# Routed row kernel: the last eight tiles' SiLU results as stationary operand of products onto the selected sums

## The chip, the cores and the metric

The kernel runs on the eight cores of one Trainium2 chip. Every core runs the same program on its own inputs; no core waits for another. The time is the device time of the slowest core, in microseconds. The engines of a core are TensorE (PE; its weight loads are listed apart as PEld), VectorE (DVE), ScalarE (ACT), GpSimd (POOL) and SyncE (SP), which issues most of the DMAs.

## What is computed

The reference normalises x, and adds to it an attention-like scan with an output projection and a mixture-of-experts block. What the change touches is the routed part of that block, which lands in one row of the output per core:

```python
scores = softmax(xf @ w_gate.T); ...            # top 2 of 8 experts, in the best groups
flat_idx = topk_idx.reshape(-1)                 # values 0..7, also used as row numbers
routed_in = xf[flat_idx] * weights.reshape(-1, 1)
h = silu(_grouped_mm(routed_in, w1, counts)) * _grouped_mm(routed_in, w3, counts)
out = shared.at[flat_idx].add(_grouped_mm(h, w2, counts))
```

The rows that are gathered and added to are only the first eight. Core c therefore sums, over all 8192 tokens that picked c, silu(weight * a[expert group]) times weight * b[expert group], where a and b are its one row times w1 and w3. The sum over tokens is taken first, and w2 is applied to the result.

## The kernel before

The 8192 tokens are 64 tiles of 128. For each tile DVE writes `ws`: 128 tokens by 32 columns, in which the token's weight stands in the column of its expert group, once as the high part (columns 0 to 7 and 16 to 23) and once as the low rest (8 to 15). `weights(q)` makes it for a quarter of the tiles: `hot` is the 0/1 choice of the group, times `row_wh` (L810) and `row_wl` (L814). PE transposes `ws` (`weight_transposes`, L1078), and DVE copies it back (`copy_weights`, L819).

The closing part goes in eight groups n of eight tiles. `gather(n)` (L1094) multiplies the transposed weights with `a_blk` and leaves weight * a for eight tiles, 128 by 1024, in one of two pairs of PSUM banks. ACT applies SiLU to it into `s_rows` (L469); the eighth group in two halves of 512, each with its own signal `row_act_ready`. `reduce(n)` (L1109) multiplies each tile's `ws`, 128 tokens by 32 columns as the stationary operand, with its SiLU rows, 128 tokens by 128, as the moving one, and accumulates onto `p_acc`. The output partitions are four slots of 32, so that four tiles go to four column groups of PE. It signals `reduced`. PE's loop runs `gather(n + 2)` before `reduce(n)`.

Then DVE waits for all eight groups, copies `p_acc` to `acc_sb` (L845) and signals `acc_ready`. On PE stand meanwhile two products of ones that feed nothing (`keep_clock(2)`, L948). L1133 multiplies `acc_sb` with `sel`, a 0/1 matrix of 128 by 8, which adds up the four slots and the high and low parts: `p_h`, 128 by 8. DVE multiplies with `b_f` (L847), PE keeps its clock with two more products (L1134) and then applies w2 to the eight columns in four column groups (`quarters`, L1059, called in L1138; 64 load-and-matmul pairs). DVE adds the row's other parts (L850), and SP stores it (L280). On DVE's queue `copy_weights(3)` is followed by `add_o(3)` (L523, twice) and `add_d(3)` (L531), which finish the last quarter of the core's own output; SP stores that quarter when `add_d(3)` is done (L278).

All order is written out by hand with semaphores; each engine runs its own instructions in the order of the text. f32 products are issued as two pairs of a weight load and a matmul each.

Of the kernel before, what the change touches and what calls it, by code (L numbers as in the profile page):

```python
# [4 lines left out]
P = 128  # L5
# [10 lines left out]
CT = CHUNK // P  # L16
NTT = TOKENS // P
E, GRP, HID = 8, 4, 128
QTR = DIM // 4
SLOT = 32  # L20
# [16 lines left out]
ROW_BUFS = 4  # L37
# [11 lines left out]
def build(nc, x_t, x_own, x_row, small, w_up, w_down, w_o, w1, w2, w3, identity, consts, out_own, out_row):  # L49
    f32, f32r, bf16, i32 = mybir.dt.float32, mybir.dt.float32r, mybir.dt.bfloat16, mybir.dt.int32  # L50
    ALU = mybir.AluOpType
    ACT = mybir.ActivationFunctionType
    AX = mybir.AxisListType
    V, G, A, T = nc.vector, nc.gpsimd, nc.scalar, nc.tensor
# [8 lines left out]
    with ctx:  # L63
        def sb(name, shape, dt=f32):
            return ctx.enter_context(nc.sbuf_tensor(name, shape, dt))

        def sem(name):
            return ctx.enter_context(nc.semaphore(name))
# [8 lines left out]
        s_rows = xt[:, 0, 2 * CHUNK:4 * CHUNK].rearrange("p (u n) -> p u n", u=ROW_BUFS)  # L77
# [32 lines left out]
        sel = cst[:, C_SEL:C_SEL + E]  # L110
# [60 lines left out]
        row_w = sb("row_w", [P, NTT])  # L171
# [4 lines left out]
        hot = sb("hot", [P, CT, E])  # L176

        ws = sb("ws", [P, NTT, SLOT])
# [9 lines left out]
        b_f = sb("b_f", [P, E])  # L188
        a_blk = sb("a_blk", [P, 2, HID], f32r)
        acc_sb = sb("acc_sb", [P, HID])  # L190

        pairs = [ctx.enter_context(nc.psum_tensor("pair%d" % i, [P, 1024], f32)) for i in range(4)]
        bank = [pairs[i // 2][:, (i % 2) * 512:(i % 2 + 1) * 512] for i in range(8)]
# [9 lines left out]
        p_a, p_y, p_acc = bank[7][:, 0:HID], bank[1][:, 0:QTR], bank[1][:, P:P + HID]  # L203
# [3 lines left out]
        p_h = bank[0][:, 0:E]  # L207
# [35 lines left out]
        ws_step, ws_ready, ws_tr = sem("ws_step"), sem("ws_ready"), sem("ws_tr")  # L243
        ws_sb = sem("ws_sb")
        gathered, row_act_ready, reduced = sem("gathered"), sem("row_act_ready"), sem("reduced")
        acc_ready, h_sum, h_row_ready, routed, row_done = (
            sem(n) for n in ("acc_ready", "h_sum", "h_row_ready", "routed", "row_done"))

# [223 lines left out]
        def _(dve):  # L472
# [40 lines left out]
            def add_d_parts(at):  # L513
                dve.wait_ge(d_drained, at.stop // OT)
                dve.wait_ge(o_added, 1 + at.start // 4)
                V.tensor_tensor(own[:, at, :], own[:, at, :], d_part_sb[:, at, :], ALU.add).then_inc(y_ready, 1)

            def add_o(i):
                dve.wait_ge(o_ready, i + 1)
                for t in range(OT):  # L520
                    n = OT * i + t
                    at = (TT * (n % 2)) + n // 2
                    last = V.scalar_tensor_tensor(own[:, n, :], o_bank[:, t * DIM:(t + 1) * DIM], rms[:, at:at + 1],  # L523
                                                  own[:, n, :], ALU.mult, ALU.add)
                last.then_inc(o_added, 1)

            def add_d(i):
                dve.wait_ge(d_ready, i + 1)
                dve.wait_ge(o_added, 3)
                y = own[:, OT * i:OT * i + OT, :]  # L530
                V.tensor_tensor(y, y, d_bank.rearrange("p (t d) -> p t d", t=OT), ALU.add).then_inc(y_ready, 1)  # L531
# [285 lines left out]
            def copy_weights(q):  # L817
                dve.wait_ge(ws_tr, q + 1)
                V.tensor_copy(ws_t[q], p_wst).then_inc(ws_sb, 1)  # L819
# [18 lines left out]
            weights(3)  # L838
            add_d_parts(slice(4, 6))
            copy_weights(3)  # L840
            add_o(3)
            add_d(3)

            dve.wait_ge(reduced, NTT // 8)
            V.tensor_copy(acc_sb[:, :], p_acc).then_inc(acc_ready, 1)  # L845
            dve.wait_ge(h_sum, 1)
            V.tensor_tensor(h_row, p_h, b_f[:, :], ALU.mult).then_inc(h_row_ready, 1)  # L847
# [5 lines left out]
        def _(pe):  # L853
# [82 lines left out]
            def d_part(i, tiles=range(OT)):  # L936
                pe.wait_ge(h_ready, 2 * (i // 2) + 2)
                if i:
                    pe.wait_ge(d_drained, i)
                at = OT * (i % 2)  # L940
                last = out_products(d_bank, lambda t, k: gated[:, i // 2, k, (at + t) * P:(at + t + 1) * P], wdn, tiles)
                if OT - 1 in tiles:
                    last.then_inc(d_ready, 1)

            def keep_clock(n):

                for _ in range(n):
                    T.matmul(bank[6][:, 0:P], ones[:, :], ones[:, :], start=True, stop=True)  # L948
# [4 lines left out]
            for k in range(KC):  # L953
                last = T.matmul(p_wg, avg[:, :], wg[:, k, :], start=(k == 0), stop=(k == KC - 1))
# [27 lines left out]
            for k in range(KC):  # L982
                last = T.transpose(p_row[:, k * E:k * E + E], row_n[:, k * P:(k + 1) * P], ident[0:E, 0:E])
# [30 lines left out]
            for k in range(KC):  # L1014
                for c in range(4):
                    last = T.matmul(p_s[SLOT * c:SLOT * c + SLOT, :], row_x[:, k, :], wup[:, k, c * P:(c + 1) * P],
                                    start=(k == 0), stop=(k == KC - 1))
# [15 lines left out]
            for k in range(KC):  # L1033
                for c in range(4):
                    w = (w1_sb, w3_sb)[c // 2]
                    last = T.matmul(p_ab[SLOT * c:SLOT * c + SLOT, :], row_x[:, k, :],  # L1036
                                    w[:, k, 4 * (c % 2):4 * (c % 2) + 4, :].rearrange("p g h -> p (g h)"),
                                    start=(k == 0), stop=(k == KC - 1))
# [4 lines left out]
            for g in range(4):  # L1043
                last = T.transpose(p_ab_t[:, g * P:(g + 1) * P], ab_sb[:, g * P:(g + 1) * P], ident)
# [3 lines left out]
            for q in range(NCH):  # L1048
                last = T.matmul(p_count, ones_b[:, :], picked[:, CT * q:CT * q + CT, :].rearrange("p t e -> p (t e)"),
                                start=(q == 0), stop=(q == NCH - 1))  # L1050
# [6 lines left out]
            def quarters(w, weights, start, stop):  # L1057
                for c in range(4):
                    last = T.matmul(p_y[SLOT * c:SLOT * c + w.shape[1], :], w, weights[:, c * QTR:(c + 1) * QTR],  # L1059
                                    start=start, stop=stop)  # L1060
                return last
# [5 lines left out]
            for k in range(KC):  # L1067
                last = quarters(row_en[:, k, :], wo[:, k, :], False, k == KC - 1)
# [3 lines left out]
            def weight_transposes(q):  # L1072
                pe.wait_ge(ws_ready, 2 * q + 2)
                if q:
                    pe.wait_ge(ws_sb, q)
                for j in range(4):
                    t = CT * q + 4 * j
                    last = T.transpose(p_wst[:, j * P:(j + 1) * P],  # L1078
                                       ws[:, t:t + 4, :].rearrange("p t r -> p (t r)"), ident)
                last.then_inc(ws_tr, 1)  # L1080

            def gather(n):

                q = n // 2
                pe.wait_ge(ws_sb, q + 1)
                if n == 0:
                    pe.wait_ge(a_ready, 4)
                if n >= 2:
                    pe.wait_ge(row_act_ready, n - 1)
                for j in range(2):  # L1090
                    at = (2 * n + j) % 4
                    for u in range(2):
                        rows_u = slice(2 * SLOT * u, 2 * SLOT * u + 2 * SLOT)
                        last = T.matmul(z[n % 2][:, u * TILE + j * DIM:u * TILE + (j + 1) * DIM],  # L1094
                                        ws_t[q][rows_u, at * P:(at + 1) * P],
                                        a_blk[rows_u, :, :].rearrange("p t h -> p (t h)"), start=True, stop=True)
                last.then_inc(gathered, 1)

            def reduce(n):

                pe.wait_ge(row_act_ready, n + 1)
                if n == 0:
                    pe.wait_ge(row_added, 1)
                for at in range(8):
                    if n == NTT // 8 - 1 and at == 4:
                        pe.wait_ge(row_act_ready, n + 2)
                    c = at % 4
                    j = 4 * (at % 4 // 2) + 2 * (at // 4) + at % 2
                    last = T.matmul(p_acc[SLOT * c:SLOT * c + SLOT, :], ws[:, 8 * n + j, :],  # L1109
                                    s_rows[:, n % ROW_BUFS, at * HID:(at + 1) * HID],  # L1110
                                    start=(n == 0 and at < 4), stop=(n == NTT // 8 - 1 and at >= 4))
                last.then_inc(reduced, 1)

            weight_transposes(0)
            o_part(3, [0])
# [2 lines left out]
            o_part(3, [1])  # L1118
            weight_transposes(1)
            d_part(3, [0])  # L1120
            for n in range(NTT // 8):
                if n + 2 < NTT // 8:
                    gather(n + 2)
                if n == 0:
                    d_part(3, [1])
                if n in (0, 2):
                    weight_transposes(n // 2 + 2)
                reduce(n)

            pe.wait_ge(ws_sb, NCH)  # L1130
            keep_clock(2)
            pe.wait_ge(acc_ready, 1)
            T.matmul(p_h, acc_sb[:, :], sel, start=True, stop=True).then_inc(h_sum, 1)  # L1133
            keep_clock(2)  # L1134
            pe.wait_ge(w2_in, 16)
            pe.wait_ge(h_row_ready, 1)
            for g in range(E):
                last = quarters(h_row[:, g:g + 1], w2_sb[:, g, :], g == 0, g == E - 1)  # L1138
# [85 lines left out]
```

## Time and profile before

| | us |
|---|---|
| median of 3 runs | 78.15 (78.11 to 78.59) |
| the profiled execution | 78.31 |
| its span on the slowest core, 3 | 76.5 |
| spans of the eight cores | 75.4 to 76.5 |
| PE busy in it | 71.2 |
| DVE busy | 59.2 |
| ACT busy | 47.6 |

The span runs from the first to the last instruction of one core; the execution holds something around it. Busy times of an engine are averages over stages that have different limits; what the change is worth is read from the stage that it is in. In the timeline, instructions of one kind that follow each other are merged: "0.53 ... x4" is from the start of the first to the end of the last, so that with the length d of one the step from start to start is (0.53 - d) / 3. PEld is the loading of stationary operands, which can run beside matmuls. In a shape such as "128*32 128x128" the first pair is the stationary operand and the second the moving one.

### The profile page before, as it was taken

Reading aid. Unit: us, or ns where it says so; the run is one execution under the profiler, and the core shown is the slowest. Engines: PE = TensorE matmul, PEld = TensorE weight load, DVE = VectorE, ACT = ScalarE, POOL = GpSimd, SP = SyncE. Lnnn points to the kernel's source line nnn. Section 1 sums busy time; section 2 is a strip of 40 time slices with the busy share of each in tenths; the row PEclk is TensorE's granted clock in tenths of the full one; section 3 lists DMA queues with packets and bytes.
Section 4 is the critical chain, followed back from the end, with each engine's and each line's share of the span. In section 5 each row is a group of like instructions: output and inputs, shape, how many; then the busy total and the mean of one; then the engine's idle time right before and its main releaser. Section 6 shows DMA issues by size and latency. Waiting matters only on the chain.

```text
span 76.5 us, 1901 instructions; the slowest of 8 cores (75.4 to 76.5 us)
## 1 busy us (share of the span) xinstructions
PE 71.2 (93%) x744; PEld 46.1 (60%) x744; DVE 59.2 (77%) x197; ACT 47.6 (62%) x69; POOL 9.7 (13%) x30
## 2 busy tenths in 40 slices
PE   3999896999999999999999999999799999999970
PEld 3999742636553453534453887358486777767750
DVE  2076767899999588699999999999989998982210
ACT  0296655399992959949493759835546644769200
POOL 6017227400000003500000200000700000000000
PEclk9999999999999999999999999999999999999999
DMA  1899999999999899830999894000000024032100
GB/s 13 248 195 276 319 305 276 306 353 351 381 304 347 308 317 349 291 116 11 302 246 296 233 385 173 17 0 0 0 9 4 0 102 172 0 137 107 39 9 1
DMA packets 4681, 13.96 MB, mean 182 GB/s; under 512 B 568, under 2 KB 832, under 8 KB 4544
## 3 DMA queue, kind: packets, MB, share of 16 engines
q1 hardware_dynamic: 4216, 13.63, 55.9%
q10 hardware_dynamic: 456, 0.21, 1.3%
q8 instruction: 6, 0.10, 0.6%
q14 instruction: 3, 0.02, 0.1%
HBM read 12.79 MB, written 1.05 MB: 181 GB/s over the span
## 4 chain that ended last, share of the span: by engine, by line
PE 75%; DMA 10%; POOL 3%; ACT 3%; DVE 2%; SPq 2%; issue 1%; POOLq 0%; DVEq 0%
PE pair L925 18%; PE pair L880 17%; PE pair L868 16%; DMA own<-x_own 10%; PE pair L1109 6%; PE pair L1094 4%; PE pair L1078 3%; PE pair L1036 2%; PE pair L1059 2%; PE pair L948 2%; ACT xn L383 1%; PE pair L859 1%; PE pair L889 1%; PE pair L918 1%; SPq L261 1%
## 5 line engine op out<-in xcount | busy, mean ns | idle before, releaser
L868 PE MATMUL pair<-xnt,wup 128*128 128x512 f32 x32 | 15.9, 611 | 0.0
L469 ACT ACTIVATE xt<-pair 128x1024 f32<-128x1024 f32 (+1 forms) x9 | 8.1, 929 | 3.9 <-PE pair L1094 3.9
L948 PE MATMUL pair<-ones 128*128 128x128 f32 x48 | 8.5, 335 | 1.3 <-DVE ones_b L722 1.3
L948 PEld LDWEIGHTS pair<-ones 128*128 128x128 f32 x48 | 7.6, 243 | 1.5 <-DVE ones_b L722 1.3
L355 ACT ACTIVATE sq_b<-xt 128x2048 f32<-128x2048 f32 x4 | 7.6, 1908 | 1.1 <-DMA xt<-x_t 1.0
L925 PE MATMUL pair<-wdn,xn 128*128 128x256 f32 x32 | 8.1, 392 | 0.0
L925 PE MATMUL pair<-wo,e_sb 128*128 128x256 f32 x32 | 8.0, 389 | 0.0
L868 PEld LDWEIGHTS pair<-xnt,wup 128*128 128x128 f32 x32 | 5.3, 190 | 4.6 <-issue 4.3
L880 PE MATMUL pair<-xt,wgx 128*32 128x256 f32 x112 | 7.4, 382 | 0.0
L925 PEld LDWEIGHTS pair<-wdn,xn 128*128 128x128 f32 x32 | 5.7, 189 | 1.7 <-issue 0.8
L925 PEld LDWEIGHTS pair<-wo,e_sb 128*128 128x128 f32 x32 | 5.7, 190 | 1.1 <-ACT xt L423 0.2
L355 ACT ACTIVATE sq<-xt 128x2048 f32<-128x2048 f32 x3 | 5.7, 1909 | 0.8 <-DMA xt<-x_t 0.8
L486 DVE BATCH_NORM_STATS2 stats<-own 128x6 f32<-128x256 f32 x8 | 3.0, 418 | 3.7 <-DMA own<-x_own 3.7
L880 PEld LDWEIGHTS pair<-xt,wgx 128*32 128x32 f32 x112 | 3.3, 109 | 3.4 <-issue 1.5
L1109 PE MATMUL pair<-xt,ws 128*32 128x128 f32 x128 | 4.9, 278 | 0.0
L383 ACT ACTIVATE xn<-own,shift,rstd 128x256 f32<-128x256 f32 x5 | 2.9, 597 | 2.9 <-POOL shift L305 2.9
L880 PE MATMUL pair<-sq_b,wsq 128*32 128x256 f32 x64 | 4.2, 380 | 0.0
L1094 PE MATMUL pair<-a_blk,ws_tr_sb 64*128 64x256 f32 x32 | 3.7, 322 | 0.0
L1109 PEld LDWEIGHTS pair<-xt,ws 128*32 128x32 f32 x128 | 3.1, 109 | 1.1 <-issue 0.3
L859 PE MATMUL pair<-ident,xn 128*128 128x128 f32 x16 | 2.5, 281 | 1.2 <-ACT xn L383 1.2
L317 POOL TENSOR_TENSOR rms<-rms,power 128x8 f32<-128x8 f32 x1 | 1.6, 1633 | 15.7 <-DVE rms L543 15.7
L428 ACT ACTIVATE xt<-pair 128x512 f32<-128x512 f32 x3 | 1.8, 598 | 2.9 <-PE pair L925 2.9
(182 smaller groups left out, 127.6 us busy)
## 6 DMA issues: line engine op xcount, KB each, us to landing
xt<-x_t SPq DMA_DIRECT2D x7, 1024.0 KB, 17.7
xt<-w SPq DMA_DIRECT2D x4, 512.0 KB, 8.2
own<-x_own SPq DMA_DIRECT2D x4, 256.0 KB, 5.8
sq<-w SPq DMA_DIRECT2D x1, 1024.0 KB, 12.7
out_own<-own SPq DMA_DIRECT2D x4, 256.0 KB
wup<-w_up SPq DMA_DIRECT2D x1, 512.0 KB, 7.6
wdn<-w_down SPq DMA_DIRECT2D x1, 256.0 KB, 21.4
wo<-w_o SPq DMA_DIRECT2D x1, 256.0 KB, 18.8
```

Source lines behind the costliest of these rows:

```text
L355: A.activation(sq_of[a][:, :, h * HALF:h * HALF + HALF], xt[:, :, HALF * j:HALF * j + HALF], ACT.Square).then_inc(sq_ready, 1)
L383: A.activation(xn[:, n, :], own[:, n, :], ACT.Identity, bias=shift[:, n:n + 1], scale=rstd[:, n:n + 1]).then_inc(xn_ready[i], 1)
L469: A.activation(s_rows[:, n % ROW_BUFS, part], z[n % 2][:, part], ACT.Silu).then_inc(row_act_ready, 1)
L486: V.bn_stats(stats[:, t, :], own[:, t, :]).then_inc(stat_step, 1)
L859: last = T.transpose(tp[i // 2][k][:, (at + t) * P:(at + t + 1) * P], xn[:, OT * i + t, k * P:(k + 1) * P], ident)
L868: last = T.matmul(up[i][2 * m + n], wup[:, k, cols], xnt[:, i, k, :], start=(k == 0), stop=(k == KC - 1))
L880: last = T.matmul(to[:, halves, :], w[:, SLOT * slot:SLOT * slot + SLOT], groups[:, c, halves, :], start=(start and j == 0), stop=(stop an ...
L925: last = T.matmul(bank_of[:, t * DIM:(t + 1) * DIM], rows_of(t, k), w[:, k, :], start=(k == 0), stop=(k == KC - 1))
L948: T.matmul(bank[6][:, 0:P], ones[:, :], ones[:, :], start=True, stop=True)
L1078: last = T.transpose(p_wst[:, j * P:(j + 1) * P], ws[:, t:t + 4, :].rearrange("p t r -> p (t r)"), ident)
L1094: last = T.matmul(z[n % 2][:, u * TILE + j * DIM:u * TILE + (j + 1) * DIM], ws_t[q][rows_u, at * P:(at + 1) * P], a_blk[rows_u, :, :].rear ...
L1109: last = T.matmul(p_acc[SLOT * c:SLOT * c + SLOT, :], ws[:, 8 * n + j, :], s_rows[:, n % ROW_BUFS, at * HID:(at + 1) * HID], start=(n == 0 ...
```

## The change

The eighth group is taken out of `reduce`. DVE's copy of `p_acc` waits for seven groups. DVE makes a further array `w_last`, for the last eight tiles `hot` times the full weight, 128 tokens by 8 columns a tile. On PE `reduce_last` waits for the copy, issues the product with `sel` onto `p_h` as before but leaves the sum open, and then adds eight products onto it: the SiLU rows of a tile (128 tokens by 128) as stationary operand and `w_last` of that tile (128 by 8) as moving operand. The first four wait for the first half of the SiLU, the others for the second. The signal `h_sum` comes with the last of them. The two clock-keeping products ahead of L1133 are gone; those behind it stay.

```diff
--- before.py
+++ after.py
@@ -188,6 +188,7 @@
         b_f = sb("b_f", [P, E])
         a_blk = sb("a_blk", [P, 2, HID], f32r)
         acc_sb = sb("acc_sb", [P, HID])
+        w_last = sb("w_last", [P, 8, E])
 
         pairs = [ctx.enter_context(nc.psum_tensor("pair%d" % i, [P, 1024], f32)) for i in range(4)]
         bank = [pairs[i // 2][:, (i % 2) * 512:(i % 2 + 1) * 512] for i in range(8)]
@@ -243,6 +244,7 @@
         ws_step, ws_ready, ws_tr = sem("ws_step"), sem("ws_ready"), sem("ws_tr")
         ws_sb = sem("ws_sb")
         gathered, row_act_ready, reduced = sem("gathered"), sem("row_act_ready"), sem("reduced")
+        w_last_ready = sem("w_last_ready")
         acc_ready, h_sum, h_row_ready, routed, row_done = (
             sem(n) for n in ("acc_ready", "h_sum", "h_row_ready", "routed", "row_done"))
 
@@ -838,10 +840,12 @@
             weights(3)
             add_d_parts(slice(4, 6))
             copy_weights(3)
+            V.tensor_tensor(w_last[:, :, :], hot[:, 8:CT, :], row_w[:, NTT - 8:NTT].unsqueeze(2).to_broadcast([P, 8, E]),
+                            ALU.mult).then_inc(w_last_ready, 1)
             add_o(3)
             add_d(3)
 
-            dve.wait_ge(reduced, NTT // 8)
+            dve.wait_ge(reduced, NTT // 8 - 1)
             V.tensor_copy(acc_sb[:, :], p_acc).then_inc(acc_ready, 1)
             dve.wait_ge(h_sum, 1)
             V.tensor_tensor(h_row, p_h, b_f[:, :], ALU.mult).then_inc(h_row_ready, 1)
@@ -1102,14 +1106,30 @@
                 if n == 0:
                     pe.wait_ge(row_added, 1)
                 for at in range(8):
-                    if n == NTT // 8 - 1 and at == 4:
+                    c = at % 4
+                    last = T.matmul(p_acc[SLOT * c:SLOT * c + SLOT, :], ws[:, 8 * n + tile_at(at), :],
+                                    s_rows[:, n % ROW_BUFS, at * HID:(at + 1) * HID],
+                                    start=(n == 0 and at < 4), stop=(n == NTT // 8 - 2 and at >= 4))
+                last.then_inc(reduced, 1)
+
+            def tile_at(at):
+
+                return 4 * (at % 4 // 2) + 2 * (at // 4) + at % 2
+
+            def reduce_last():
+
+                n = NTT // 8 - 1
+                pe.wait_ge(acc_ready, 1)
+                T.matmul(p_h, acc_sb[:, :], sel, start=True, stop=False)
+                for at in range(8):
+                    if at == 0:
+                        pe.wait_ge(w_last_ready, 1)
+                        pe.wait_ge(row_act_ready, n + 1)
+                    if at == 4:
                         pe.wait_ge(row_act_ready, n + 2)
-                    c = at % 4
-                    j = 4 * (at % 4 // 2) + 2 * (at // 4) + at % 2
-                    last = T.matmul(p_acc[SLOT * c:SLOT * c + SLOT, :], ws[:, 8 * n + j, :],
-                                    s_rows[:, n % ROW_BUFS, at * HID:(at + 1) * HID],
-                                    start=(n == 0 and at < 4), stop=(n == NTT // 8 - 1 and at >= 4))
-                last.then_inc(reduced, 1)
+                    last = T.matmul(p_h, s_rows[:, n % ROW_BUFS, at * HID:(at + 1) * HID], w_last[:, tile_at(at), :],
+                                    start=False, stop=(at == 7))
+                last.then_inc(h_sum, 1)
 
             weight_transposes(0)
             o_part(3, [0])
@@ -1118,7 +1138,7 @@
             o_part(3, [1])
             weight_transposes(1)
             d_part(3, [0])
-            for n in range(NTT // 8):
+            for n in range(NTT // 8 - 1):
                 if n + 2 < NTT // 8:
                     gather(n + 2)
                 if n == 0:
@@ -1128,9 +1148,7 @@
                 reduce(n)
 
             pe.wait_ge(ws_sb, NCH)
-            keep_clock(2)
-            pe.wait_ge(acc_ready, 1)
-            T.matmul(p_h, acc_sb[:, :], sel, start=True, stop=True).then_inc(h_sum, 1)
+            reduce_last()
             keep_clock(2)
             pe.wait_ge(w2_in, 16)
             pe.wait_ge(h_row_ready, 1)
```

## Rows read from the trace of the kernel before

**Rows 1.** The profile page: its first line and PE's busy time.
```profile
span 76.5 us, 1901 instructions; the slowest of 8 cores (75.4 to 76.5 us)
...
PE 71.2 (93%) x744; PEld 46.1 (60%) x744; DVE 59.2 (77%) x197; ACT 47.6 (62%) x69; POOL 9.7 (13%) x30
```

**Rows 2.** The chain that ended last, its end: start us, us, what.
```profile
70.12 1.61 PE pair L1109 x48
...
72.37 0.16 PE pair L1133 x2
...
73.07 1.05 PE pair L1059 x64
```

**Rows 3.** Timeline of 60 to 77 us, its tail; columns: start us, us, engine line op.
```profile
68.15 3.09 ACT L469 ACTIVATE xt<-pair 128x1024 f32<-128x1024 f32 x4 [0.59 <-PE pair L1094]
...
69.04 0.38 PEld L1109 LDWEIGHTS pair<-xt,ws 128*32 128x32 f32 x16
...
71.30 0.16 PEld L1109 LDWEIGHTS pair<-xt,ws 128*32 128x32 f32 x8 [0.22 <-ACT xt L469]
71.65 0.52 PEld L948 LDWEIGHTS pair<-ones 128*128 128x128 f32 x4 [0.20 <-issue]
...
71.79 0.29 DVE L845 COPY acc_sb<-pair 128x128 f32<-128x128 f32 x1 [2.38 <-PE pair L1109]
72.14 0.30 PEld L1133 LDWEIGHTS pair<-cst,acc_sb 128*128 128x128 f32 x2
...
72.56 0.17 DVE L847 TENSOR_TENSOR sq<-pair,b_f 128x8 f32<-128x8 f32 x1 [0.48 <-PE pair L1133]
73.00 0.89 PEld L1059 LDWEIGHTS pair<-sq 128*1 128x1 f32 x64
...
74.22 0.22 DVE L850 TENSOR_TENSOR row_y<-row_y,pair 128x64 f32<-128x64 f32 x1 [1.49 <-PE pair L1059]
74.46 0.66 SPq L280 DMA_DIRECT2D out_row<-row_y  x1
```

**Rows 4.** Groups of instructions of 60 to 76.5 us: shapes xcount | busy us, mean ns.
```profile
L1109 PE MATMUL pair<-xt,ws 128*32 128x128 f32 x128 | 4.9, 278 | 0.0
...
L1109 PEld LDWEIGHTS pair<-xt,ws 128*32 128x32 f32 x128 | 3.1, 109 | 1.1 <-issue 0.3 <-ACT xt L469 0.2
...
L1059 PEld LDWEIGHTS pair<-sq 128*1 128x1 f32 x64 | 0.9, 83 | 0.1
...
L1133 PEld LDWEIGHTS pair<-cst,acc_sb 128*128 128x128 f32 x2 | 0.3, 188 | 0.0
```

**Rows 5.** Timeline of PE's weight loads alone, in four short stretches.
```profile
1.32 3.70 PEld L948 LDWEIGHTS pair<-ones 128*128 128x128 f32 x17 [1.32 <-DVE ones_b L722]
...
5.11 1.20 PEld L948 LDWEIGHTS pair<-ones 128*128 128x128 f32 x10
...
6.23 0.53 PEld L954 LDWEIGHTS pair<-par,avg 128*128 128x128 f32 x4
...
44.13 0.41 PEld L1024 LDWEIGHTS pair<-row_sq,avg 128*128 128x128 f32 x3
```

**Rows 6.** Timeline of PE, 70.13 to 70.86 us: the sixth and seventh group's products.
```profile
70.05 1.08 PE L1109 MATMUL pair<-xt,ws 128*32 128x128 f32 x32
```

**Rows 7.** Timeline of DVE, 66 to 72 us.
```profile
66.11 0.28 DVE L814 TENSOR_TENSOR ws<-hot,row_wl 128x128 f32<-128x128 f32 x1
...
67.14 0.69 DVE L819 CAST ws_tr_sb<-pair 128x512 fp32r<-128x512 f32 x1
...
68.72 0.69 DVE L531 TENSOR_TENSOR own<-own,pair 128x512 f32<-128x512 f32 x1
```

**Rows 8.** Core 0 by stretches: busy us (x instructions), then granted TensorE clock, DMA, GB/s.
```profile
71.00:73.00 2.00, 1.90 (x72) 1.59 (x70) 0.17 (x1) 0.00 (x0) 0.00 (x0) 1.00 0.03 8
73.00:75.00 2.00, 0.00 (x0) 0.00 (x0) 0.22 (x1) 0.00 (x0) 0.00 (x0) 1.00 0.00 1
75.00:75.35 0.35, 0.00 (x0) 0.00 (x0) 0.00 (x0) 0.00 (x0) 0.00 (x0) 0.61 0.00 0
```

## The prediction

> **What bounds the kernel now.** Start with the cores and the page: core 3 is the slowest, 76.5 us of the execution's 78.31 us, so 1.8 us lie around its span, and TensorE (PE) is busy 93% of it [rows 1]. An average of 93% says nothing about one change, so go next to the end of the chain of work that ended last [rows 2]. It runs along PE to the last microsecond: the reducing products of L1109, a few clock-keeping products of L948, the product that sums the selected rows (L1133), the quarters of L1059, then one DVE addition and the row's store. The change sits in this stretch, so whatever it does to the time of the L1133 step it does to the end, one for one, unless something else ends later.
>
> Third, the timeline of that tail, because the chain merges what matters [rows 3]. Read it backwards from 76.5. The quarters load first at 73.00; from there to the end nothing is touched by the change (3.5 us). Before them stand the two clock-keeping products after L1133, and the last L1133 load starts at 72.14 + 0.30 - 0.19 = 72.25 (two loads, 0.30 in all, one of them 0.19 [rows 4]). So **72.25 is the mark to follow: last load of the group that makes the sum, 0.75 us ahead of the quarters' first load.** DVE's L847 (72.56 to 72.73) lies inside these 0.75 us and does not set the quarters' start. What precedes the mark: ScalarE's last SiLU half ends at 68.15 + 3.09 = 71.24, its four products load from 71.30 and end, by the chain, at 70.12 + 1.61 = 71.73 [rows 2, 3], DVE copies the sums out from 71.79 for 0.29, and the first L1133 load starts at 72.14.
>
> **Removed.** The last eight tiles no longer go through the L1109 form. One product is two load-and-matmul pairs in f32 (128 pairs for 64 products, 2 for the one of L1133) [rows 4], so 16 pairs go. In the form 128*32 four products sit side by side: 16 loads take 0.38 in all, 0.11 the last of them, which is (0.38 - 0.11)/15 = 0.018 us from load to load [rows 3, 4]. They are cheap, and only the second half of them, 71.30 to 71.73, comes after the SiLU on the path. Also gone are two clock-keeping products (four pairs, 71.65 to 72.17 [rows 3]); they run under DVE's copy, so their removal gives nothing.
>
> **Moved.** DVE's copy of the sums now waits for seven eighths only. The seventh group's matmuls are the last of the 32 pairs that start at 70.05 and end 1.08 later, at 71.13 [rows 6]. Product end to first L1133 load is 72.14 - 71.73 = 0.41 us today (signal, 0.29 of copy, signal) [rows 3], so the L1133 load can start at 71.13 + 0.41 = 71.54, which is 0.60 earlier. DVE is free for it: it has been idle for 2.38 us when today's copy comes [rows 3].
>
> **Added on DVE.** One multiplication with 64 results per partition, behind the third copy of weights. The nearest rows are L850 with 64 elements, 0.22 us, and L814 with 128, 0.28 [rows 3, 7]; I take 0.22. Queued behind it are the two additions of L523 and the one of L531, which then ends at 68.72 + 0.69 + 0.22 = 69.63 [rows 7]. Nothing on PE waits for these, and the copy of the sums comes 1.5 us later. The fourth output store, which waits for L531, leaves SP 0.22 later, and the row's store that follows it on SP is issued at 74.46 [rows 3], 4.8 us behind, so I count nothing. Were DVE busy up to the copy, it would cost its 0.22. Its result is there by 67.14 + 0.69 + 0.22 = 68.05 [rows 7], long before any product needs it.
>
> **Added on PE: the term that decides.** Eight products with a SiLU tile as stationary operand, 128*128, and 8 moving columns, behind the L1133 product on PE's queue. Together that is 9 products, **18 loads of 128 columns**. What does such a step cost when the moving side is tiny? The trace has it: the two products of L954 with 9 columns have four loads in 0.53, (0.53 - 0.19)/3 = 0.113 a step; three loads of L1024 with one column take 0.41, (0.41 - 0.19)/2 = 0.110; the two of L1133 with 8 columns 0.30 - 0.19 = 0.11; ten of L948 with 128 columns 1.20, (1.20 - 0.19)/9 = 0.112 [rows 3 to 5]. One column or 128: the step is the same, so the load sets it, and making the moving side 8 columns wide saves nothing. I take 0.112.
>
> From below it is bounded by 0.018 (L1109's four-abreast loads) and, farther, by L1059's one-column loads, (0.89 - 0.08)/63 = 0.013 [rows 3, 4]; from above by the full 0.19 of a load with no overlap. The four rows of the same stationary shape are the near ones.
>
> The waits inside the row of products do not bind. The first SiLU half is ready before 71.24, the second at 71.24, and the L1133 load alone starts at 71.54. If each of the two places with a wait cost PE the 0.20 of idle that it shows ahead of L948 [rows 3], 0.4 would be added; I count nothing, because L1109's groups follow each other through such waits (32 pairs with two of them in 1.08) [rows 6], and keep 0.4 for the range.
>
> **Sum.** Last load of the sum: 71.54 + 17 x 0.112 = 73.44, against 72.25: **+1.19 us**. The 0.60 gained by copying early is spent, and 1.8 us of loads stand where 0.4 us of four-abreast products stood after the SiLU. Everything behind keeps its 0.75 and 3.5 us: L847 at 73.75, quarters at 74.19, span 77.7. All eight cores run this same tail, so the slowest stays the slowest. On the profiled execution: 78.31 + 1.19 = 79.50. That execution is 0.16 above the median of 78.15, so for the median **79.34 us**.
>
> A rule of the Trainium skill to weigh here, page "TensorE: Matmul & The Clock Gate", section "Back-to-back issue gap": a stream of load-and-matmul pairs with 128 columns is sustained at about 81 ns a pair. The rows above show 110 to 113 for f32. By the page's figure the sum would be an estimated 71.54 + 17 x 0.081 - 72.25 = +0.67, or 78.8. I go by the rows.
>
> **Rivals.**
>
> *Not slower: the loads go at the four-abreast pace.* If 18 loads step by 0.018 the mark comes at 71.54 + 0.31 = 71.85, 0.40 earlier: 77.75 for the median (77.66 by the 0.013 of single-column loads), still within 1%. It decides below (72.25 - 71.54)/17 = 0.042 a step. For it: the SiLU no longer has a copy behind it, and all needed data are there at 71.54. Against it: four rows of the right shape at 0.110 or more. Chance 0.04.
>
> *Loads overlap in part.* A step between the two paces, 0.065 say, gives 71.54 + 1.11 - 72.25 = +0.40, 78.55; up to 0.087 a step the result is within 1% (+0.78). This is the side on which the page's 81 ns lies. Against it, again, the one-column row: there was nothing to wait for but the load, and it stepped by 0.110. Chance 0.05.
>
> *The clock falls in the thinned stretch.* From the start of the seventh group's last matmul, 71.13 - 0.28 = 70.85 [rows 4, 6], to 71.54 PE issues nothing, and then it streams only 8 columns a step for 2 us. On core 0, after a stretch without any PE work (73 to 75), the last row reads a granted clock of 0.61, so part of it at 1.2 GHz; through core 0's whole tail before that it reads 1.00, 2.4 GHz [rows 8]. What the lower level costs is seen at the start of the kernel, where 17 loads of L948 take 3.70 us, over 0.2 a step against the later 0.112 [rows 5]; that the start is at the low level I infer from this. If the clock fell ahead of the quarters only, their 1.05 [rows 2] would nearly double: 80.3 for the median. For it: the new stretch has fewer columns than any in this kernel. Against it: the pause is only 0.7 us, and core 0 kept 1.00 through the quarters with their single-column loads. Chance 0.11. The same page ("HAM oscillation") says that gaps in PE's work bring the half-rate clock back; the row of core 0 agrees for an engine at rest, and no row here shows it for one that only loads.
>
> **How the numbers follow.** The forecast's own case has 0.80 and lies between 79.1 (steps of 0.108, a run at the low side of the spread) and 79.75 (the 0.4 for waits). The range of 8 in 10 reaches a little to both neighbours, 78.9 to 80.2. A measurement of this kernel can tell about 1%, 0.78 us, from no change. Faster by that much needs the whole sum to cost less than nothing: 0.02, part of the four-abreast case. Within 1%: the rest of that case and the partial overlap, 0.07. Slower: the forecast, 0.80, and the clock, 0.11, together 0.91.
>
> **What would show it.** In the changed kernel's timeline: the copy L845's successor near 71.2 in place of 71.79; one unbroken row of 18 loads, 128*128, some 2.1 us long; the DVE multiplication by b_f near 73.75; the row's store near 75.65; granted clock 1.00 to the end. Two idle pieces inside the row of loads would show that the waits do cost. A step clearly under 0.1 us would make the prediction wrong, and so would a copy that still waits until 71.7.

## The result and the profile after

The changed kernel takes 81.23 us (median of 7 runs, 80.29 to 91.39) against 78.23 (7 runs, 78.06 to 78.59): ratio 1.0337, interval 1.028 to 1.0395. It is slower by 3.0 us by the medians and by 2.6 by the ratio, where 1.2 were forecast. (This ratio, and all ratios and counts of cores below, leave out executions in the chip's slower state, here those of 81.24, 81.23 and 91.39 us.) The profiled execution took 81.04 us, and its cores are the first thing to read: span, then mean granted clock.

```profile
core 0: 77.1 us, clock 0.981
core 1: 77.4 us, clock 0.972
core 2: 77.6 us, clock 1.000
core 3: 78.7 us, clock 0.959
core 4: 79.2 us, clock 0.959
core 5: 76.9 us, clock 1.000
core 6: 78.0 us, clock 0.975
core 7: 77.7 us, clock 0.971
```

In the profiled execution before, no core was under 0.998. Now six of eight are at 0.981 or less, and the two slowest, 3 and 4, are the lowest. So there are two tails to read. The first is core 5's, at full clock throughout (timeline; columns as in [rows 3]; L849, L1123, L1130, L952, L851, L1063 and L854 are now the copy of the sums, the product with `sel`, the eight products, clock keeping, the product with `b_f`, the quarters and the row's addition):

```profile
69.78 0.59 ACT L471 ACTIVATE xt<-pair 128x512 f32<-128x512 f32 x1
70.33 0.29 DVE L849 COPY acc_sb<-pair 128x128 f32<-128x128 f32 x1 [1.65 <-PE pair L1110]
70.73 0.30 PEld L1123 LDWEIGHTS pair<-cst,acc_sb 128*128 128x128 f32 x2 [0.74 <-issue]
...
70.95 1.87 PEld L1130 LDWEIGHTS pair<-w_last,xt 128*128 128x128 f32 x16
...
72.74 0.53 PEld L952 LDWEIGHTS pair<-ones 128*128 128x128 f32 x4
...
73.39 0.89 PEld L1063 LDWEIGHTS pair<-sq 128*1 128x1 f32 x64
...
74.60 0.22 DVE L854 TENSOR_TENSOR row_y<-row_y,pair 128x64 f32<-128x64 f32 x1 [1.48 <-PE pair L1063]
```

Against [rows 3]: the SiLU ends at 70.37 and the row's addition starts 4.23 later, where it was 74.22 - 71.24 = 2.98 before. That is +1.25 us. The 16 loads of the eight products step by (1.87 - 0.19)/15 = 0.112. The copy starts ahead of the SiLU's end, as planned. The four loads of clock keeping and the quarters last as long as before (0.53, 0.89). So at full clock the change costs what its loads cost.

The second is core 4, the slowest:

```profile
69.75 1.08 ACT L471 ACTIVATE xt<-pair 128x512 f32<-128x512 f32 x2
...
70.79 0.29 DVE L849 COPY acc_sb<-pair 128x128 f32<-128x128 f32 x1 [1.66 <-PE pair L1110]
71.20 0.30 PEld L1123 LDWEIGHTS pair<-cst,acc_sb 128*128 128x128 f32 x2 [0.75 <-issue]
...
71.42 2.34 PEld L1130 LDWEIGHTS pair<-w_last,xt 128*128 128x128 f32 x16
...
73.64 0.97 PEld L952 LDWEIGHTS pair<-ones 128*128 128x128 f32 x4
...
73.89 0.17 DVE L851 TENSOR_TENSOR sq<-pair,b_f 128x8 f32<-128x8 f32 x1 [2.81 <-PE pair L1130]
74.83 1.60 PEld L1063 LDWEIGHTS pair<-sq 128*1 128x1 f32 x64 [0.22 <-issue]
...
76.86 0.22 DVE L854 TENSOR_TENSOR row_y<-row_y,pair 128x64 f32<-128x64 f32 x1 [2.80 <-PE pair L1063]
77.11 0.65 SPq L282 DMA_DIRECT2D out_row<-row_y  x1
```

Here the SiLU ends at 70.83 and the row's addition starts 6.03 later, another 1.80. From first load to last load of the eight products 2.01 (2.34 - 0.33) in place of 1.68, +0.33; from there to the quarters' first load 1.40 in place of 0.76, +0.64; from there to the row's addition 2.03 in place of 1.21, +0.82. All of it is PE's, and the same core by stretches shows why (after the busy times of the five engines stands the granted clock):

```profile
71.00:72.50 1.50, 1.27 (x12) 1.30 (x12) 0.08 (x1) 0.00 (x0) 0.00 (x0) 1.00 0.00 0
72.50:73.50 1.00, 1.00 (x8) 1.00 (x8) 0.00 (x0) 0.00 (x0) 0.00 (x0) 0.61 0.00 0
73.50:74.80 1.30, 1.30 (x6) 1.11 (x6) 0.17 (x1) 0.00 (x0) 0.00 (x0) 0.50 0.00 0
74.80:76.80 2.00, 1.92 (x65) 1.60 (x64) 0.00 (x0) 0.00 (x0) 0.00 (x0) 0.50 0.03 8
```

It is 1.00, 2.4 GHz, up to 72.5, and 0.50, 1.2 GHz, from 73.5 to the end; the 0.61 between is 0.78 us at 0.50, so it fell at 72.7. On the six cores it fell while the thin products, the clock keeping or the quarters ran. For the profiled executions the account is 78.31 + 1.25 + 1.80 = 81.36, less the 0.41 by which this core's last SiLU ended earlier than that of the slowest core before (70.83 against 71.24): 80.95, against 81.04 measured.

I call **tail** the time from the end of the last SiLU to the start of the row's addition: 2.97 on each of the eight cores before (to the hundredth), 4.22 on cores 2 and 5 after, 4.38 to 6.02 on the others.

### The profile page after: what moved, and what is told of

Its sections match the earlier page's. It is cut to its first block, busy times and chain, and to the rows that moved or that the text cites. A ratio compares the mean times of both kernels' runs of the same rounds, so it can differ in the third digit from the quotient of the medians.

```text
span 79.2 us, 1896 instructions; the slowest of 8 cores (76.9 to 79.2 us)
## 1 busy us (share of the span) xinstructions
PE 73.5 (93%) x740; PEld 48.5 (61%) x740; DVE 59.2 (75%) x198; ACT 47.4 (60%) x69; POOL 9.8 (12%) x30
## 3 DMA queue, kind: packets, MB, share of 16 engines
HBM read 12.79 MB, written 1.05 MB: 175 GB/s over the span
## 4 chain that ended last, share of the span: by engine, by line
PE 76%; DMA 9%; POOL 3%; ACT 3%; DVE 2%; SPq 2%; issue 2%; POOLq 0%; DVEq 0%
PE pair L929 17%; PE pair L884 16%; PE pair L872 15%; DMA own<-x_own 9%; PE pair L1110 5%; PE pair L1098 4%; PE pair L1063 3%; PE pair L1130 3%; PE pair L1082 3%; PE pair L1040 2%; ACT xn L385 1%; PE pair L863 1%; PE pair L952 1%; PE pair L893 1%; PE pair L922 1%
## 5 line engine op out<-in xcount | busy, mean ns | idle before, releaser
L952 PE MATMUL pair<-ones 128*128 128x128 f32 x44 | 8.0, 343 | 1.3 <-DVE ones_b L724 1.3
L952 PEld LDWEIGHTS pair<-ones 128*128 128x128 f32 x44 | 7.2, 251 | 1.3 <-DVE ones_b L724 1.3
L1110 PE MATMUL pair<-xt,ws 128*32 128x128 f32 x112 | 4.3, 278 | 0.0
L304 POOL TENSOR_TENSOR rstd<-var_eps,power 128x2 f32<-128x2 f32 x4 | 2.9, 722 | 5.2 <-DVE neg_mean L494 5.2
```

The lines of the kernel that those rows point to most:

```text
L304: G.tensor_tensor(rstd[:, at], var_eps[:, at], power[:, :].to_broadcast([P, OT]), ALU.pow)\
```

## The experiments

Two things had to be told apart: what the loads cost, and why the clock fell. For the second there were two theories at first: the products with 8 columns are too thin for the clock to stay up; or the hole does it, the 0.7 us in which PE waits for the copy and in which the two clock-keeping products stood. "Fallen" counts, over the executions of a kernel, the cores with a mean clock under 0.985; for the changed kernel they are 25 of 32, for the kernel before, beside runs 1 to 4, 0 of 96. (On core 5 above the row's addition starts 2.3 us before the end of the span; a clock that falls to half only behind it leaves a mean of 0.985 or more.)

### 1. Wide moving operand, padded with zeros

```diff
-        w_last = sb("w_last", [P, 8, E])
+        w_last = sb("w_last", [P, 8, P])     # and sel_w, [P, P]; zeroed by GpSimd
-                    last = T.matmul(p_h, s_rows[...], w_last[:, tile_at(at), :], ...
+                    last = T.matmul(p_hw, s_rows[...], w_last[:, tile_at(at), :], ...   # p_hw: 128 columns
```

> The changed kernel, only that the moving operands of the nine closing products are padded with zeros from 8 to 128 columns. Thin-stream theory (18 weight loads at 0.112 us set the time, +1.25 us; and the clock falls because 8 columns a step are too little work): the loads set the step as before, so the stretch is no longer, but the granted clock stays at 1.00 on all cores, the tail from the end of the last SiLU to the last addition stays at 4.2 us, about 79.4 us. Rival, the hole (the clock falls because of the 0.7 us without PE work after the seventh group and the missing clock-keeping products): the clock falls on most cores as in the changed kernel, about 81.2 us. Rival, moving columns count in the step: tail over 5 us at full clock.

Measured: 80.2 us, ratio 1.02 (1.0126 to 1.0273); 0 of 32 fallen; tail 4.22 on all eight cores. So moving columns cost nothing beside the load, and with 128 of them the clock holds. But the time is over the 79.4 expected. The zeroing, 0.95 us on GpSimd, ran where VectorE prepares the tail, and the steps from the choice of experts (`picked`) to the group ends took 3.4 us on core 3 in place of 2.4. Most of that is one instruction, the cast of `row_wh`, which took 0.18 before:

```profile
55.59 0.95 POOL L338 MEMSET w_last<- 128x1024 f32 x1
55.73 0.99 DVE L722 CAST row_wh<-row_w 128x32 fp32r<-128x32 f32 x1
```

On the eight cores it took 0.54 to 1.05. This is a side effect of the experiment; run 9 is without it.

### 2. Clock-keeping products put back

```diff
+            keep_clock(2)
             reduce_last()
             keep_clock(2)
```

> The changed kernel with the two clock-keeping products put back ahead of the wait for the copied sums; they fill 0.45 of the 0.7 us hole and delay nothing. Thin-stream theory: the clock still falls on most cores, about 81.2 us. Hole rival: granted clock 1.00, about 79.4 us.

Measured: 79.45 us, ratio 1.0103 (1.0034 to 1.0171); 1 of 24 fallen. My thin-stream theory had said that the clock falls all the same. It does not: two spare products bring back nearly all of the 1.8 us. The profiled execution, in the timeline of its slowest core, 5 (it took 80.75 us, as this core's last SiLU ended at 72.43, 1.4 us after that of any other; the clock is 1.00 on all eight):

```profile
72.24 0.52 PEld L952 LDWEIGHTS pair<-ones 128*128 128x128 f32 x4 [0.20 <-issue]
...
72.38 0.29 DVE L849 COPY acc_sb<-pair 128x128 f32<-128x128 f32 x1 [1.66 <-PE pair L1110]
72.72 0.30 PEld L1123 LDWEIGHTS pair<-cst,acc_sb 128*128 128x128 f32 x2
...
72.94 1.87 PEld L1130 LDWEIGHTS pair<-w_last,xt 128*128 128x128 f32 x16
...
76.59 0.22 DVE L854 TENSOR_TENSOR row_y<-row_y,pair 128x64 f32<-128x64 f32 x1 [1.48 <-PE pair L1063]
```

The tail is 4.16 on all cores. That is 2.97 + 1.19, the very sum of the prediction; the 0.06 more in the changed kernel is in the step from the copy to the first load: 72.38 + 0.29 to 72.72 is 0.05 here, with PE at work just before, and 70.33 + 0.29 to 70.73 is 0.11 on core 5 of the changed kernel, where PE had been idle.

### 3. Products ahead of the sum

```diff
-                T.matmul(p_h, acc_sb[:, :], sel, start=True, stop=False)
                 for at in range(8): ...
+                pe.wait_ge(acc_ready, 1)
+                T.matmul(p_h, acc_sb[:, :], sel, start=False, stop=True).then_inc(h_sum, 1)
```

> The changed kernel with the eight products issued ahead of the product with the copied sums, so that they start in the hole. By the load step of 0.112 the last load comes about 0.5 us earlier: tail of 3.7 to 3.8 us at full clock. Thin-stream theory: as many thin loads, so the clock still falls on some or most cores: 79.5 to 80.8 us. Hole rival: no hole is left, clock 1.00, about 78.9 us.

Measured: 80.2 us, ratio 1.0182 (1.0104 to 1.0259); 16 of 32 fallen. Cores that keep the clock have a tail of 3.68, 0.54 under the changed kernel's; those that lose it, 4.04 to 4.24. Filling the hole with thin products is not enough: half of the cores still fall, so an idle PE is not needed for it. Loads and quarters on the slowest core of the profiled execution:

```profile
71.61 1.86 PEld L1128 LDWEIGHTS pair<-w_last,xt 128*128 128x128 f32 x16 [0.20 <-issue]
...
73.39 0.30 PEld L1131 LDWEIGHTS pair<-cst,acc_sb 128*128 128x128 f32 x2
...
74.26 1.37 PEld L1063 LDWEIGHTS pair<-sq 128*1 128x1 f32 x64
```

The quarters' 64 loads take 1.37 in place of 0.89: here the clock falls while they run.

### 4. The kernel before without the two products

```diff
-            keep_clock(2)
             pe.wait_ge(acc_ready, 1)
             T.matmul(p_h, acc_sb[:, :], sel, start=True, stop=True).then_inc(h_sum, 1)
```

> The kernel before without the two clock-keeping products ahead of the product that sums the slots; nothing else is changed. Thin-stream theory: clock 1.00 through the tail, 78.2 us, within 0.3%. Hole rival: the clock falls on several cores before the quarters, 79 us or more.

Measured: 78.37 us, ratio 1.0006 (0.9978 to 1.0034); 0 of 80 fallen. Removing the products from the kernel before costs only the 0.06 (tail 3.03 on all cores): 71.69 + 0.29 to 72.09 is 0.11.

```profile
71.69 0.29 DVE L845 COPY acc_sb<-pair 128x128 f32<-128x128 f32 x1 [2.38 <-PE pair L1109]
72.09 0.30 PEld L1132 LDWEIGHTS pair<-cst,acc_sb 128*128 128x128 f32 x2 [0.74 <-issue]
...
72.96 0.89 PEld L1059 LDWEIGHTS pair<-sq 128*1 128x1 f32 x64
```

With the second run this makes a square:

| fallen cores | clock-keeping products there | gone |
|---|---|---|
| four-abreast products of 128 columns | 0 of 96 (before) | 0 of 80 (run 4) |
| eight loads-only products of 8 columns | 1 of 24 (run 2) | 25 of 32 (the change) |

Neither alone makes the clock fall, but for one core of run 2. Both together do, on most cores. Run 3 adds that what matters of the clock-keeping products is not only that they fill the pause: there thin products fill it, and half of the cores fall. What exactly the clock follows, no run measured.

### 5, 6 and 7. Zeroing moved; with it products first; with that f32r

```diff
             G.memset(ws[:, :, 3 * E:SLOT], 0.0).then_inc(zeros_set, 1)
+            G.memset(w_last[:, :, :], 0.0).then_inc(wide_set, 1)       # all three
+            G.memset(sel_w[:, :], 0.0).then_inc(wide_set, 1)
...
# 6 and 7: products ahead of the sum, as in run 3; 7 alone, with w_last in f32r too:
+        s_last = sb("s_last", [P, 2 * TILE], f32r)
+                    to = s_last[:, part] if last else s_rows[:, n % ROW_BUFS, part]
```

> The first experiment again, with the zeroing of the padded operand moved to a time when GpSimd and VectorE have little to do, since there it delayed the stage ahead of the tail by 0.5 us on average. If the thin products and the missing clock-keeping products together make the clock fall, padding to 128 columns alone keeps granted clock 1.00 on all cores: tail from the end of the last SiLU to the last addition 4.22 us, about 79.5 us. If the padding held the clock only through the delay, the clock falls again and the time is 81 us.

> Padded to 128 columns and the eight products ahead of the product with the copied sums. Loads at 0.112 us a step, started in the hole: tail 3.68 us as on the undisturbed cores of the third experiment, granted clock 1.00, about 78.9 to 79.0 us, still 0.7 us over the kernel before. Rival, the hole as the cause of the fall: the same here, so this run is for the load step alone: a tail of 2.97 or less would mean that the loads are not what costs.

> As the sixth, with SiLU results and weights of the last eight tiles written in the rounded f32r form, so that each of the eight products is one load and one matmul. Load theory: 8 + 2 loads in place of 18; the last four products wait for the second SiLU half, then 4 + 2 loads: tail 2.6 to 2.8 us, 0.2 to 0.4 us under the kernel before, 77.8 to 78.1 us. If a load in this form takes twice the step, the tail is 3.6 and the time 78.9 us.

Measured: ratios 1.0258 (1.0204 to 1.0311), 1.0167 (1.0125 to 1.0209) and 1.0057 (1.0024 to 1.009). The tails are as expected, 4.22, 3.68 and 2.78 on nearly every core (one of the seventh has 2.81); fallen 1 of 32, 0 of 32 and 0 of 80. The times are not: they lie 0.8 to 1.0% above what the tails give, and the last SiLU ends at 71.7 to 71.9 on the average of the cores. In run 8, measured beside them and without zeroing, it ends at 71.2, and the ratio is what the tail gives. The profiles show where the time goes: VectorE's last scaling of `xn`, which runs beside the zeroing, takes 1.66 to 1.81 us on every core of the three runs and 0.77 on every core of run 8, and the choice of experts (`picked`) starts 0.4 to 0.6 later on average. The one fallen core of run 5 fell between 10 and 14.5 us and reads 1.00 through its tail. The runs settle the tails, and their times say nothing of the change.

### 8. Only the last four tiles

```diff
-                for at in range(8):
+                for at in range(4 if n == NTT // 8 - 1 else 8):       # reduce: 7.5 groups
...
-                for at in range(8):
+                for at in range(4, 8):                                # reduce_last
```

> The changed kernel with the new form for the last four tiles only; the four of the first SiLU half go through the four-abreast form as before, and the copy waits for them. Load theory: the copy comes 0.22 us later than in the changed kernel and 8 loads go: last load 0.6 us over the kernel before, tail 3.5 to 3.6 us at full clock. The thin stretch is half as long; if the clock depends on thin products and hole together, it falls on fewer cores than in the changed kernel: 78.8 to 79.8 us.

Measured: 79.51 us, ratio 1.0075 (1.0039 to 1.0111); 0 of 40 fallen; tail 3.55 on all cores. Half as many thin products behind the same hole: the clock holds, and the loads cost as computed.

```profile
69.68 2.09 ACT L471 ACTIVATE xt<-pair 128x1024 f32<-128x1024 f32 x3
...
72.35 0.30 PEld L1123 LDWEIGHTS pair<-cst,acc_sb 128*128 128x128 f32 x2 [0.74 <-issue]
...
72.57 0.97 PEld L1128 LDWEIGHTS pair<-w_last,xt 128*128 128x128 f32 x8
...
75.32 0.22 DVE L854 TENSOR_TENSOR row_y<-row_y,pair 128x64 f32<-128x64 f32 x1 [1.48 <-PE pair L1063]
```

### 9. Wide without zeroing

```diff
-            V.tensor_tensor(w_last[:, :, :], hot[:, 8:CT, :], row_w[...].to_broadcast([P, 8, E]), ...
+            V.tensor_tensor(w_last[:, :, :].rearrange("p t (r e) -> p t r e", e=E),
+                            hot[:, 8:CT, :].unsqueeze(2).to_broadcast([P, 8, P // E, E]), ...
```

> The changed kernel, the moving operands of the nine closing products filled up to 128 columns by repeating their 8 columns (written by the same one VectorE instruction, some 1.2 us in place of 0.2, under the 1.5 us that VectorE has to spare), so nothing is zeroed and nothing ahead of the tail moves. Both-together theory (thin products and the missing clock-keeping products make the clock fall jointly): granted clock 1.00, tail 4.22 us, ratio to the kernel before 1.016. If columns do not matter to the clock: it falls, ratio 1.03.

Measured: 79.5 us, ratio 1.0163 (1.0132 to 1.0194); 0 of 32 fallen; tail 4.22 on all cores. This is the changed kernel with its hole, its loads and its order, and by the ratios 1.4 us faster (0.0174 of 78.2), with 128 columns moved at each step and not 8 (the product with `sel` included). VectorE's longer instruction, 1.2 us in place of 0.22, stays covered: VectorE is idle for 0.65 us ahead of its copy. The timeline of its slowest core:

```profile
69.98 1.08 ACT L472 ACTIVATE xt<-pair 128x512 f32<-128x512 f32 x2
...
71.42 0.30 PEld L1126 LDWEIGHTS pair<-cst,acc_sb 128*128 128x128 f32 x2 [0.74 <-issue]
...
71.64 1.87 PEld L1133 LDWEIGHTS pair<-w_last,xt 128*128 128x128 f32 x16
...
74.07 0.89 PEld L1066 LDWEIGHTS pair<-sq 128*1 128x1 f32 x64
...
75.28 0.22 DVE L857 TENSOR_TENSOR row_y<-row_y,pair 128x64 f32<-128x64 f32 x1 [1.38 <-PE pair L1066]
```

The same 18 loads, (1.87 - 0.19)/15 = 0.112 a step, and the quarters in 0.89. So 1.25 us are the loads, and the rest is the clock: 1.4 of the 2.6 us by the ratios, 1.80 in the tail of the profiled execution's slowest core.

### 10, 11 and 12. The form with half the loads

```diff
# 10: runs 3 and 7 together, w_last [P, 8, E] in f32r; 11: also, and 12: the kernel before with
-            keep_clock(2)
+            keep_clock(1)      # the one ahead of the quarters
```

> The changed kernel with two edits: the eight products ahead of the product with the copied sums, and SiLU results and weights of the last eight tiles in the rounded f32r form, one load and one matmul a product; 8 moving columns. Load theory: tail 2.78 us as in the seventh run, 0.19 us under the kernel before, ratio 0.9975. The thin stretch is 10 loads, as in the eighth run, so the clock holds in nearly all executions. If thinness alone were enough, it falls on several cores and the ratio is over 1.005.

> The tenth with one clock-keeping product in place of two ahead of the quarters: the quarters' first load then waits for VectorE's product, not for PE, 0.2 us earlier: tail 2.56 to 2.6 us, ratio 0.995, if the clock holds; if the second product is what holds it, cores fall ahead of the quarters and the ratio is 1.00 or more.

> The kernel before with one clock-keeping product in place of two ahead of the quarters, to tell what of the eleventh run is the change's own: tail 2.75 to 2.8 us against 2.97, granted clock 1.00, ratio 0.9975. If clock keeping ahead of the quarters holds the clock there, cores fall.

Measured: 78.18 us, ratio 0.9981 (0.9948 to 1.0014), tail 2.78 on all cores; 77.9 us, 0.9961 (0.9935 to 0.9988), tail 2.66; 78.21 us, 0.9984 (0.996 to 1.0008), tail 2.84. None fallen (of 96, 80 and 96). Run 10, slowest core:

```profile
70.46 1.09 ACT L473 ACTIVATE s_last<-pair 128x512 fp32r<-128x512 f32 x2
71.36 0.97 PEld L1130 LDWEIGHTS pair<-w_last,s_last 128*128 128x128 f32 x8 [0.20 <-issue]
...
72.25 0.30 PEld L1133 LDWEIGHTS pair<-cst,acc_sb 128*128 128x128 f32 x2
...
74.33 0.22 DVE L856 TENSOR_TENSOR row_y<-row_y,pair 128x64 f32<-128x64 f32 x1 [1.48 <-PE pair L1065]
```

Eight loads, (0.97 - 0.19)/7 = 0.111 a step: a load in this form costs as much as one in f32, and there are half as many. The idea of the change then gains 0.19 us, within what can be told; with one clock-keeping product less it is 0.4% under the kernel before, by an interval that leaves 1 out. Run 12 has part of this without the change (0.9984, an interval that holds 1), so run 11 does not show a gain of the change alone. The price is that SiLU results and weights of these tiles are held as f32r, the type in which the kernel elsewhere keeps only the high part of a weight. One product instead of two saved 0.12 to 0.13, not the 0.2 expected.

## Why the prediction was wrong

**The step that failed: the clock's term, put at nothing.** The sum kept the granted clock at 1.00 to the end, and counted nothing for the two clock-keeping products that went. The clock fell instead, on 25 of 32 cores, and cost 1.80 us on the slowest core of the profiled execution beside the 1.25 of the loads. As a rival, "the clock falls in the thinned stretch" had a chance of 0.11 and a price of 80.3 us; it came, and with it 81.23.

**Its price.** I let the clock fall only ahead of the quarters, some 0.95. On the slowest core it fell at 72.7, 1.5 us after the first load of the sum, and clock keeping and part of the products were slow as well: 1.80. The row from which I took the cost of the lower level was also misread: the 17 loads at the start of the kernel do step by over 0.2, but the profile lists a granted clock of 1.00 for 1.5 to 4.5 us there. Core 4 of the changed kernel is the row to use: at 0.50, the loads of clock keeping step by (0.97 - 0.33)/3 = 0.213 in place of (0.53 - 0.19)/3 = 0.113.

**Its chance.** Against it I held that the pause was short and that core 0 had kept 1.00 through its quarters. Both are true and neither bears on the case: run 4 shows the pause alone harmless, and run 9 shows 18 loads in a row harmless as long as each moves 128 columns. What I did not weigh is the two together: no spare products ahead, then 2 us of products with 8 columns each.

**"Their removal gives nothing" (the clock-keeping products).** This is the step by which the fall could come. They were off the path, and I took that for having no effect. Run 2 puts them back: ratio 1.0103 in place of 1.0337. Apart from the clock, they cost 0.06 by themselves, as the first load starts 0.11 and not 0.05 after the copy when PE has been idle.

**Held: the term of the loads.** 18 loads at 0.112, +1.19: measured +1.19 with the clock-keeping products back (run 2), +1.25 without. That the moving columns do not count in the step (run 9), that the waits within the row of products cost nothing (one merged row of 16 loads), and that VectorE's new instruction is covered (it idles 1.65 us ahead of the copy on core 5, and the tail is the same 4.22 in run 9, where the instruction is longer) held as well. The four-abreast pace and the partial overlap are out: in no run do the loads of these products step by under 0.11. The Trainium skill's sustained 81 ns a pair ("TensorE: Matmul & The Clock Gate", "Back-to-back issue gap") does not hold for these f32 loads; the measurement decides.

**Still open.** Why a given core falls and its neighbour does not, in the same execution, was not settled; nor which of the 18 loads would have to be wide. The same page of the Trainium skill ("HAM oscillation") warns of gaps in PE's work. This trace adds that PE need not be idle: on core 4 the loads filled it (PEld busy for the whole stretch of 72.5 to 73.5) and the clock fell in it.

## What to carry to other kernels

An operand made stationary costs its load, here 0.112 us a load of 128 columns and two loads a product in f32, however little moves past it: eight columns are no cheaper than 128, and 32-column operands four abreast went at (1.08 - 0.28)/31 = 0.026 from product to product [rows 4, 6]. Before a spare product that keeps the clock is removed as hidden, ask what the stretch behind it gives PE to do, and price the fall over everything that follows, not over its last stage. Where products are bound by their loads, try to fill the moving side up: here 128 columns in place of 8 left the tail at 4.22 us, and the clock stayed at 1.00 (run 9).

## What the runs showed of the hardware that was not expected

On cores 3 and 4 the clock fell on an engine that had stood idle for 0.7 us and was loading weights when it fell, each load followed by 8 columns. With 128 columns behind each load (run 9), or with two spare products in the pause (run 2, but for one core of 24), it stayed up. A load after a wait in which PE was idle starts 0.11 us after its releaser, and 0.05 when PE was at work (runs 2 and 4). Zeroing 128 by 1024 values on GpSimd, 0.95 us on an engine that waits most of the time, went at both places with a longer VectorE instruction on every core: 0.54 to 1.05 in place of 0.18 (run 1), 1.66 to 1.81 in place of 0.77 (runs 5 to 7). With the same tail, run 5 has a ratio of 1.0258 (1.0204 to 1.0311) and run 9, without zeroing, 1.0163 (1.0132 to 1.0194).
